# Key projections of groups 2 to 8 as three float32r products of split operands

## What was changed

For g = 1 to 7 the keys become `k_hi·c_hi + k_hi·c_lo + k_lo·c_hi`, twelve float32r matmuls in place of four float32 ones; group 0 stays as it was. ScalarE copies the context (128x1024) once and the key weights (128x512) of each group to float32r, VectorE subtracts to get the remainders. The remainder of the key weights is written over the weights in `raw`: `handed_on` gives a buffer's memory on to the buffer named next.

```diff
+        def handed_on(name, shape, dt):
+            with nc.sbuf_tensor(name, shape, dt) as t:
+                return t
...
-        normed = sb("normed", [P, TILES, EMB], F32)
+        normed = handed_on("normed", [P, TILES, EMB], F32)
+        c_hi = sb("c_hi", [P, KT, TOK], F32R)
+        c_lo = sb("c_lo", [P, KT, TOK], F32R)
...
-        rope_rows = sb("rope_rows", [P, TILES, 2 * HEAD_DIM], F32)
+        rope_rows = handed_on("rope_rows", [P, TILES, 2 * HEAD_DIM], F32)
+        k_hi = sb("k_hi", [P, KT, HEAD_DIM], F32R)
...
-        raw = [sb(f"raw{i}", [P, KT, RAW_COLS], F32) for i in range(RAW_BUFS)]
+            raw.append(handed_on(f"raw{i}", [P, KT, RAW_COLS], F32))
+            raw_lo.append(sb(f"raw_lo{i}", [P, KT, RAW_COLS], F32R))
...
+        def key_weights(g):
+            return raw[g % RAW_BUFS][:, :, 0:HEAD_DIM]
# ScalarE
+            def key_weight_hi(g):
+                act.wait_ge(raw_in[g % RAW_BUFS], 16 * (g // RAW_BUFS + 1))
+                act.wait_ge(k_done, g)
+                act.activation(k_hi[:, :, :], key_weights(g), ACT.Copy).then_inc(k_hi_ready, 1)
...
             for n in range(2):
                 weight_hi(n)
+            act.activation(c_hi[:, :, :], c_t[:, :, :], ACT.Copy).then_inc(c_hi_ready, 1)
             act.wait_ge(rope_turned, TILES)
...
             ins.then_inc(rope_ready, 1)
+            key_weight_hi(1)
...
                 if n == 0:
                     value_out(1)
+                if n % 2 == 1 and n // 2 + 2 < KV_HEADS:
+                    key_weight_hi(n // 2 + 2)
                 if n + 4 < PAIRS:
                     weight_hi(n + 4)
# VectorE
+            def key_weight_lo(g):
+                dve.wait_ge(k_hi_ready, g)
+                dve.tensor_tensor(raw_lo[g % RAW_BUFS][:, :, 0:HEAD_DIM], key_weights(g), k_hi[:, :, :].bitcast(F32), ALU.subtract).then_inc(k_lo_ready, 1)
...
             weight_lo(1)
+            dve.wait_ge(c_hi_ready, 1)
+            dve.tensor_tensor(c_lo[:, :, :], c_t[:, :, :], c_hi[:, :, :].bitcast(F32), ALU.subtract).then_inc(c_lo_ready, 1)
             dve.wait_ge(rope_ready, 1)
             rotate_k(0)
             rotate_q(0)
+            key_weight_lo(1)
             rotate_q(1)
...
                 row_inverse(n)
+                if n % 2 == 1 and n // 2 + 2 < KV_HEADS:
+                    key_weight_lo(n // 2 + 2)
                 if n + 2 < PAIRS:
                     rotate_q(n + 2)
# TensorE, keys(g) for g > 0
-                    pe.wait_ge(raw_in[g % RAW_BUFS], 16 * (g // RAW_BUFS + 1))
+                    pe.wait_ge(k_lo_ready, g)
+                    pe.wait_ge(c_lo_ready, 1)
                     pe.wait_ge(k_mul, g)
-                for k in range(KT):
-                    ins = pe.matmul(k_ps[:, 0, :], raw[g % RAW_BUFS][:, k, 0:HEAD_DIM], c_t[:, k, :], start=(k == 0), stop=(k == KT - 1))
+                    k_lo = raw_lo[g % RAW_BUFS][:, :, 0:HEAD_DIM]
+                    steps = [(a, b, k) for a, b in ((k_hi, c_hi), (k_hi, c_lo), (k_lo, c_hi)) for k in range(KT)]
+                    for s, (a, b, k) in enumerate(steps):
+                        ins = pe.matmul(k_ps[:, 0, :], a[:, k, :], b[:, k, :], start=(s == 0), stop=(s == len(steps) - 1))
```

More of the change, by code:

```diff
@@ L135, in build @@
         pred = sb("pred", [P, CORE_BATCHES, SEQ], U8)
-        raw = [sb(f"raw{i}", [P, KT, RAW_COLS], F32) for i in range(RAW_BUFS)]
+        raw, raw_lo = [], []
+        for i in range(RAW_BUFS):
+            raw.append(handed_on(f"raw{i}", [P, KT, RAW_COLS], F32))
+            raw_lo.append(sb(f"raw_lo{i}", [P, KT, RAW_COLS], F32R))
         wo_sb = [sb(f"wo{i}", [P, GROUP, EMB], F32) for i in range(WO_BUFS)]
@@ L216, in build @@
         k_done, k_mul, k_roped = sem("k_done"), sem("k_mul"), sem("k_roped")
+        c_hi_ready, c_lo_ready = sem("c_hi_ready"), sem("c_lo_ready")
+        k_hi_ready, k_lo_ready = sem("k_hi_ready"), sem("k_lo_ready")
         q_done, q_mul, q_roped = sem("q_done"), sem("q_mul"), sem("q_roped")
@@ L735, in keys @@
                     pe.wait_ge(wk_in, 16)
-                else:
-                    pe.wait_ge(raw_in[g % RAW_BUFS], 16 * (g // RAW_BUFS + 1))
+                    for k in range(KT):
+                        ins = pe.matmul(k_ps[:, 0, :], key_weights(g)[:, k, :], c_t[:, k, :], start=(k == 0), stop=(k == KT - 1))
+                else:
+                    pe.wait_ge(k_lo_ready, g)
+                    pe.wait_ge(c_lo_ready, 1)
                     pe.wait_ge(k_mul, g)
-                for k in range(KT):
-                    ins = pe.matmul(k_ps[:, 0, :], raw[g % RAW_BUFS][:, k, 0:HEAD_DIM], c_t[:, k, :], start=(k == 0), stop=(k == KT - 1))
+                    k_lo = raw_lo[g % RAW_BUFS][:, :, 0:HEAD_DIM]
+                    steps = [(a, b, k) for a, b in ((k_hi, c_hi), (k_hi, c_lo), (k_lo, c_hi)) for k in range(KT)]
+                    for s, (a, b, k) in enumerate(steps):
+                        ins = pe.matmul(k_ps[:, 0, :], a[:, k, :], b[:, k, :], start=(s == 0), stop=(s == len(steps) - 1))
                 ins.then_inc(k_done, 1)
```

## What the kernel has to compute

```python
def _L0_xattn_ref(query, key, value, position_ids, src_mask, Wq, Wk, Wv, Wo):
    # query = layernorm(x), key = value = ctx: (32, 64, 512)
    # Wq (512, 4096), Wk and Wv (512, 1024), Wo (4096, 512), all float32
    q = (query @ Wq).reshape(nb, q_len, H, D).transpose(0, 2, 1, 3)
    k = (key @ Wk).reshape(nb, q_len, KVH, D).transpose(0, 2, 1, 3)
    v = (value @ Wv).reshape(nb, q_len, KVH, D).transpose(0, 2, 1, 3)
    q = q * cos + _rotate_half(q) * sin
    k = k * cos + _rotate_half(k) * sin
    scores = jnp.einsum('bhqd,bhkd->bhqk', q, k) / jnp.sqrt(jnp.float32(D))
    scores = jnp.where(mask == 0, jnp.float32(-1000000000.0), scores)
    attn = jax.nn.softmax(scores, axis=-1)
    x = jnp.einsum('bhqk,bhkd->bhqd', attn, v)
    return x.transpose(0, 2, 1, 3).reshape(nb, q_len, H * D) @ Wo
x = x + _L0_xattn_ref(_layernorm(x), ctx_4096, ctx_4096, ...)
x = x + _L0_ffn_ref(_layernorm(x), w_gate, w_up, w_down)
```

## Baseline

| what | value |
|---|---|
| time of the kernel, median of 3 runs | 211.98 us (210.22 to 212.29) |
| span of the profiled execution, slowest core | 210.0 us (cores 206.7 to 210.0) |
| mean granted TensorE clock, dies 0 and 1 | 0.992 and 1.000 |
| PE busy | 193.3 us (92%) |
| PEld busy | 154.4 us (74%) |
| DVE busy | 127.3 us (61%) |
| ACT busy | 100.9 us (48%) |
| POOL busy | 84.0 us (40%) |
| chain that ended last, by engine | PE 60%, DVE 18%, issue 6%, DMA 5%, ACT 5%, POOL 3% |

### One profiled run, no edit

The page is one execution under the profiler, slowest core; times in us unless marked ns, Lnnn a source line. Parts: engine busy times, 40 slices in busy tenths (PEclk is TensorE's granted clock), DMA queues, the critical chain, the costliest instruction groups (busy, mean ns, idle before and its releaser), DMA issues.

```text
span 210.0 us, 3829 instructions; the slowest of 8 cores (206.7 to 210.0 us)
## 1 busy us (share of the span) xinstructions
PE 193.3 (92%) x1386; PEld 154.4 (74%) x1386; DVE 127.3 (61%) x229; ACT 100.9 (48%) x291; POOL 84.0 (40%) x114
## 2 busy tenths in 40 slices
PE   7975999777999999799999989999999999999993
PEld 7424658676988978689788887998984447788880
DVE  1004653998959368989889998879352145422422
ACT  2005432276297545344625755794459413744440
POOL 1300012443132018357398679464451930333331
PEclk9999999998899999999999999999999999999999
DMA  4798999991194009407704915312133000000101
GB/s 121 153 291 269 252 284 350 317 341 48 42 269 141 3 16 278 159 0 235 214 0 161 248 52 172 97 37 62 51 99 129 2 0 0 3 0 5 50 3 50
DMA packets 14339, 26.27 MB, mean 125 GB/s; under 512 B 1584, under 2 KB 8752, under 8 KB 13296
## 3 DMA queue, kind: packets, MB, share of 16 engines
q1 hardware_dynamic: 14224, 25.77, 40.6%
q0 software_dynamic: 96, 0.26, 0.4%
HBM read 24.24 MB, written 0.52 MB: 118 GB/s over the span
## 4 chain that ended last, share of the span: by engine, by line
PE 60%; DVE 18%; issue 6%; DMA 5%; ACT 5%; POOL 3%; SPq 2%; POOLq 0%; DVEq 0%; ACTq 0%
PE ps L751 17%; PE ps L797 10%; PE ps L880 7%; PE ps L740 6%; DMA raw<-in_wqkv 5%; PE ps L801 5%; DVE by_sin L530 5%; PE ps L891 4%; PE ps L762 3%; PE ps L784 3%; DVE wo_lo L571 2%; DVE by_cos L527 2%; DVE wq_lo L547 2%; ACT probs L422 2%; PE ps L729 2%
## 5 line engine op out<-in xcount | busy, mean ns | idle before, releaser
L336 POOL TENSOR_TENSOR q_rot<-by_cos,by_sin 128x512 f32<-128x512 f32 x16 | 21.7, 1356 | 24.6 <-DVE by_sin L530 23.2
L422 ACT ACTIVATE probs<-ps,neg_max 128x64 f32<-128x64 f32 x64 | 19.2, 313 | 19.5 <-DVE neg_max L566 19.4
L751 PE MATMUL ps<-xr_hi,wq_hi 128*128 128x256 f32 x128 | 22.5, 299 | 5.5 <-DVE by_sin L530 4.7
L341 POOL TENSOR_TENSOR probs<-probs,row_inv 128x256 f32<-128x256 f32 x16 | 9.8, 614 | 43.7 <-DVE row_inv L583 43.7
L880 PEld LDWEIGHTS ps<-c_t,m_gu 128*128 128x128 f16 x352 | 21.3, 98 | 5.4 <-ACT by_cos L511 0.6
L751 PEld LDWEIGHTS ps<-xr_hi,wq_hi 128*128 128x128 f32 x128 | 18.0, 196 | 8.4 <-issue 6.9
L880 PE MATMUL ps<-c_t,m_gu 128*128 128x128 f16 x352 | 22.9, 219 | 0.3 <-ACT by_cos L511 0.3
L530 DVE SCALAR_TENSOR_TENSOR by_sin<-ps,sin_t 64x512 f32<-64x512 f32 x32 | 22.0, 689 | 0.4
L547 DVE TENSOR_TENSOR wq_lo<-raw,wq_hi 128x1024 fp32r<-128x1024 f32 x16 | 21.1, 1322 | 0.2
L751 PE MATMUL ps<-xr_hi,wq_lo 128*128 128x256 f32 x128 | 20.7, 284 | 0.0
L751 PE MATMUL ps<-xr_lo,wq_hi 128*128 128x256 f32 x128 | 20.6, 284 | 0.0
(11 more groups left out here) (106 smaller groups left out, 363.2 us busy)
## 6 DMA issues: line engine op xcount, KB each, us to landing
raw<-in_wqkv SPq DMA_DIRECT2D x7, 1280.0 KB, 10.7
wo<-in_wo SPq DMA_DIRECT2D x8, 1024.0 KB, 6.7
m_gu<-in_wqkv SPq DMA_DIRECT2D x8, 256.0 KB, 7.2
raw<-in_wqkv SPq DMA_DIRECT2D x2, 512.0 KB, 10.4
h_hi<-in_w_gu SPq DMA_DIRECT2D x1, 704.0 KB, 16.3
h_lo<-in_w_gu SPq DMA_DIRECT2D x1, 704.0 KB, 18.0
raw<-tern_d SPq DMA_DIRECT2D x32, 22.0 KB, 1.9
c_t<-in_ctx_t SPq DMA_DIRECT2D x4, 128.0 KB, 4.6
```

Source lines behind the costliest of these rows:

```text
L336: pool.tensor_tensor(q_rot[n % Q_BUFS][:, :, :, :].rearrange("p b h q -> p h b q"), by_sequence(by_cos[n % 2][:, :, :]), by_sequence(by_si ...
L422: ins = act.activation(probs[n % 2][:, b, :], s_bank(n)[:, b * SEQ:(b + 1) * SEQ], ACT.Exp, bias=neg_max[:, n % 2, b:b + 1], accum_out=row ...
L751: ins = pe.matmul(q_ps[:, j, :], a[:, k, c], b[:, k, :], start=(s == 0), stop=(s == len(steps) - 1))
```

## A guess before measuring

The prediction took a full VectorE to bound steps 5 to 11 and TensorE groups 2, 3 and 7: 1.6 us plus 0.6 at step 1, less 0.9, gave +1.3 us, 213.3 us, range 211.0 to 215.4.

## On the chip

New time over old: 1.0158, so slower.

| | before | after |
|---|---|---|
| time, median | 211.63 us (210.22 to 212.29, 4 runs) | 214.82 us (214.27 to 215.19, 4 runs) |
| ratio | | 1.0158 (95%: 1.0116 to 1.0199) |
| span of the profiled execution, slowest core | 210.0 us | 213.4 us |
| spans of the eight cores | 206.7 to 210.0 us | 209.5 to 213.4 us |

What follows compares the result with a forecast made beforehand.

Steps and rivals of the forecast that it cites:

- The keys are 0.3 us a group cheaper on TensorE: Key products on TensorE: twelve matmuls take some 1.6 us against 1.93, saving about 0.3 us in each of seven groups, 2.1 in all.
- The subtraction takes some 0.65 us, ahead of the rotation in odd steps: VectorE, seven times: the half-wide subtraction takes an estimated 0.65 us just ahead of the rotation that TensorE waits for.
- a full VectorE in steps 5 to 11: Steps 5, 7, 9 and partly 11: with VectorE busy 13.2 of 15 us, the subtraction lengthens its chain by about 2.3 us.
- ScalarE's copies find idle time: ScalarE: its added copies, some 0.55 us, fall into time when it has no other work.
- Half of the subtractions is absorbed, and three groups' savings count: VectorE's 1.3 us wait for scores takes perhaps half of 2.3 us, leaving 1.6; TensorE's saving counts at groups 2, 3, 7: 0.9.
- The savings at groups 3 and 7: Where TensorE limits, at groups 2, 3 and 7, cheaper keys shorten the time, 0.9 us together, about 0.3 each.
- where it had 0.3: Around step 2: the subtraction in step 1 adds 0.6 us, against group 2's saving of about 0.3 us on TensorE.
- within 1%: Whole kernel: the time stays within 1% of the kernel before; chance 0.62.
- slower by over 1%: Whole kernel: the change makes it slower by over 1%; chance 0.32.

## Afterwards

### Why the prediction held its range, and what its sum missed

**Main cause.** The kernel got 1.6% slower (214.82 us against 211.63) because VectorE's new subtraction, with a wait for ScalarE's copy ahead of it, stands in odd steps just ahead of the query rotation, for which TensorE idles. With the subtraction moved behind the rotation, and nothing else changed, the kernel took 210.05 us, 0.998 times the 210.53 us of the kernel before, run beside it. The idle time also brought TensorE's clock down more often.

The stretch from the first to the last scores matmul makes an account of it. All rows are of cores whose clock never fell in the stretch, except the last:

| kernel | stretch, us | step |
|---|---|---|
| before | 120.5 | |
| cheaper keys and the copies, subtraction left out | 118.9 | -1.6 |
| with the subtraction, behind the rotation | 119.7 | +0.8 |
| subtraction ahead of the rotation, copy early, TensorE's waits filled with products of zeros | 121.3 | +1.6 |
| the same with the copy late (the change with its clock held) | 122.6 | +1.3 |
| the changed kernel, clock falling twice | 124.7 | +2.1 |

The two rows with filled waits include what the products of zeros cost by themselves, which was not measured apart.

**The keys are 0.3 us a group cheaper on TensorE: right.** They take 1.57 to 1.62 us where they took 1.93. The Trainium skill's page "FP8 and Floating Point Precision", section "TensorE Precision Notes", says that true float32 is four passes through the array. The trace agrees: before, one float32 key matmul takes 0.48 us (1.93 us for four), about four times the 0.12 us of a float32r query matmul of the same shape. Counted so, four float32 matmuls are 16 passes against 12, and 12/16 of 1.93 us is 1.45, as an estimate from that page, near the measured 1.57. The prediction spoke of seven groups. Group 1's keys run in a part where TensorE waits for VectorE's query remainder (1.2 us after the change, 0.8 before). Of the other six, five gave 0.3 to 0.4 us each when the subtraction was left out, and the one in step 8, where the rotation sets the end, gave nothing. The stretch got 1.6 us shorter, where seven groups would be 2.1.

**The subtraction takes some 0.65 us, ahead of the rotation in odd steps: right in mechanism, a little short in size.** The trace has a median of 0.70 and a mean of 0.77 us. The prediction charged it to a full VectorE in steps 5 to 11 and to step 1. Fullness is only the smaller part: behind the rotation, the same subtraction cost 0.8 us over all steps, ahead of it 1.6 more. Step by step, against the kernel without the subtraction: behind the rotation it cost 0.4 to 0.5 us in steps 8 and 10 and nothing elsewhere; ahead of it, with the copy early and the waits filled, 0.6 to 0.7 us, about its length, in each of steps 2, 6, 8 and 10, and nothing in steps 4 and 12, where the rotation came in time anyway. VectorE has slack later in the step, after TensorE has been let go.

**"ScalarE's copies find idle time": this step failed.** ScalarE has the idle time, but its list is in order too. The copy stood behind the copy of the head outputs, which waits for a TensorE product that follows the queries. VectorE waited 0.41 us for the key copy in step 1, 1.47 us in step 3 and 1.42 in step 11. The timeline of step 3 on core 3, ScalarE first (`o_hi` is the copy of the head outputs):

```profile
67.09 0.60 ACT L447 ACTIVATE o_hi<-ps 128x512 fp32r<-128x512 f32 x1 [0.61 <-PE ps L824]
67.58 0.62 ACT L469 ACTIVATE k_hi<-raw 128x512 fp32r<-128x512 f32 x1
...
68.24 0.69 DVE L578 TENSOR_TENSOR raw_lo<-raw,k_hi 128x512 fp32r<-128x512 f32 x1 [1.47 <-ACT k_hi L469]
```

With the copy placed ahead of the head outputs, the stretch got 1.3 us shorter at full clock (121.3 against 122.6, both with TensorE's waits filled). It is also why steps 4 and 12 gave nothing back: their rotation, on time before, came 0.26 us late and ate most of the 0.33 us saved.

**Half of the subtractions is absorbed, and three groups' savings count: roughly right in sum, wrong in parts.** With the clock held, the measured loss is 2.1 us (122.6 less 120.5) where the sum had +1.3. The savings at groups 3 and 7, booked as 0.6 us of gain, came to 0.1; steps 6, 8 and 10 cost 0.3, 0.6 and 0.3 us net (TensorE's waits filled with products of zeros, against the kernel before, cores at full clock: 11.0, 10.4 and 10.55 against 10.7, 9.8 and 10.2 us), 1.2 where the prediction had 1.6; step 2 cost 0.9 net, where it had 0.3.

**The clock was not in the sum at all.** In the profiled execution of the kernel before, four cores of eight had one stretch of 3.4 us at half clock among these steps, four had none; after, six had two, one had one and one had a single stretch twice as long. The windows of 88 to 98 us on core 3, before and after (the seventh number behind the range is the mean granted clock), show one fall more:

```profile
88.00:98.00 10.00, 10.00 (x70) 8.87 (x71) 9.03 (x15) 4.29 (x12) 6.23 (x5) 1.00 0.23 75
```

```profile
88.00:98.00 10.00, 8.40 (x52) 7.73 (x53) 9.06 (x13) 3.23 (x12) 4.88 (x4) 0.83 0.01 2
```

And the timeline after, TensorE at that place, shows what stood ahead of it:

```profile
88.41 0.44 PE L812 MATMUL ps<-ident,probs 128*128 128x128 f32 x2 [0.47 <-POOL probs L358]
...
90.04 0.71 PE L791 MATMUL ps<-xr_hi,wq_hi 128*128 128x256 f32 x4 [1.19 <-DVE by_sin L556]
...
90.47 0.54 PEld L791 LDWEIGHTS ps<-xr_lo,wq_hi 128*128 128x128 f32 x4
90.94 0.89 PEld L791 LDWEIGHTS ps<-xr_hi,wq_lo 128*128 128x128 f32 x4
91.71 0.97 PEld L791 LDWEIGHTS ps<-xr_hi,wq_hi 128*128 128x128 f32 x4
92.57 0.97 PEld L791 LDWEIGHTS ps<-xr_lo,wq_hi 128*128 128x128 f32 x4
```

TensorE idles 0.47 and 1.19 us, and soon after a group of four weight loads takes 0.86 us (91.71 to 92.57) instead of 0.47 (90.47 to 90.94): 2.4 GHz has become 1.2. The queries of that step take 4.3 instead of 2.8 us. The page "TensorE: Matmul & The Clock Gate" of the Trainium skill, section "What's actually happening", says that the clock is gated by how busy TensorE has recently been; the trace agrees, and so does the run in which zeros were multiplied in the waits: the clock held, the stretch was 2.1 us shorter, and the kernel took 1.011 times the kernel before. Since the clock of the kernel before fell once on half of its cores too (in step 2 on cores 2 and 3, for 1.5 us: 122.0 against 120.5; in step 1 on cores 0 and 5, for 0.3), the change's own share is some 1.4 us in the mean of the eight cores: 124.6 less 122.7 is 1.9 with the waits filled, and 121.0 less 120.5 is 0.5 that the kernel before lost already.

So the time, 214.82 us, lies in the range of 211.0 to 215.4, but 1.5 us above the 213.3 named: the sum had +1.3 us, and +3.2 came. The likeliest outcome named, within 1% with a chance of 0.62, did not come; slower by over 1% had 0.32. That the range held is owed to its width, for no term of the sum stood for the wait for ScalarE or for the clock. In the stretch of the steps the loss is 3.6 us (124.6 less 121.0, means of eight cores). Of the 2.3 us that the sum lacks there, the clock is some 1.4, and ScalarE's place in its own list 1.3, less what was booked too dear in steps 6 to 10.

### What to carry to other kernels

Work moved to a helper engine is priced by where it stands in that engine's list: what stands ahead of the one result that the bottleneck engine waits for costs about its full length where that result was already late (0.6 to 0.7 us in each of four steps here), plus whatever it waits for itself (1.3 us in all); behind that result it cost 0.8 us over all steps. For each new instruction follow its inputs once round: does it wait on something that comes later than the work it was put ahead of? And where such an addition stretches TensorE's idle time between bursts, add the price of a fall of the clock to the sum, 0.3 to 1.5 us each in the kernels before and after, by the step where it fell.

### What the runs showed of the hardware that was not expected

- TensorE's clock fell to half after idle times of only 0.5 and 1.2 us close to each other, at over 90% busy time of the whole kernel; filling the waits with three to nine small float32 matmuls kept it up on seven cores of eight. The same waits did not bring it on every core: ahead of the queries of step 2 the kernel before waited 0.5 and 0.9 us on cores 1 and 3 alike, and the clock fell there on core 3 alone.
- A fall does not cost its full half everywhere. Core 7 after the change, with one fall, took 124.1 us, and core 3, with two, 124.7. In step 6, where the second fall comes, core 3 needs 12.5 instead of 11.1 us, but its step 8 is 9.5 instead of 10.4: VectorE catches up while TensorE is slow, and the next wait is shorter (0.4 us ahead of step 8 instead of 1.2). With the copy early, a core with one fall, in step 6, took 121.2 us, no longer than the cores that kept full clock with the waits filled as well (121.2 to 121.4): there the fall cost nothing.
- The same subtraction of 128x512 took 0.66 to 0.72 us in most steps, but 0.83 us in step 1, right behind its wait for the copy and while ScalarE read the next part of the same weights, and 1.09 us once. That neighbour alone does not explain it: in step 3 the same held, and it took 0.69 us. What slows it was not tried.
